# Eight-core two-layer block: first stage by halves, queries and second keys in turn through two banks, converting transfer for the experts

### Which function is being tuned?

```python
ln_out = _ln(hidden_states, ln_w, ln_b)
q  = _ln(_fp8_linear_pertensor(ln_out, wq, wq_scale, q_in_scale).reshape(b, s, g, hpg, d), qln_w, qln_b)
k  = _ln(_fp8_linear_pertensor(ln_out, wk, wk_scale, k_in_scale).reshape(b, s, g, d), kln_w, kln_b)
v  = _fp8_linear_pertensor(ln_out, wv, wv_scale, v_in_scale).reshape(b, s, g, d)
core = _gqa(q, k, v).reshape(b, s, nh * d)
qx = _ln(_fp8_linear_pertensor(ln_out, wqx, wqx_scale, qx_in_scale).reshape(b, s, g, hpg, d), qxln_w, qxln_b)
kx, vx = jnp.split(jnp.einsum('bsi,oi->bso', cond, w_kv_x), 2, axis=-1)
kx = _ln(kx.reshape(b, sc, g, d), kxln_w, kxln_b)
xout = _gqa(qx, kx, vx.reshape(b, sc, g, d)).reshape(b, s, nh * d)
catq = _div_clamp_fp8(jnp.concatenate([core, xout], axis=-1), proj_smooth)
attention = jnp.einsum('bsi,oi->bso', catq, wproj) * (proj_in_scale * proj_w_scale)
...
# experts, on the normalised rows
for e in range(E):
    h = jax.nn.silu(rin @ w1[e].T) * (rin @ w3[e].T)
    out_sorted = out_sorted + m * (h @ w2[e].T)
```

### What does the change do?

- Loads: all small parameters are one tensor, `par`, laid out by partition on the host; context and context weights are contiguous by partition, keys and values are loaded by halves, in the order in which they are used.
- The second normalisation of the rows becomes one formula on the first variance, and the high parts of both query inputs are made on VectorE.
- The first stage makes the keys of groups 0 to 3, and both halves of the values. The context keys of both halves stand on the two halves of the partitions. The keys of groups 4 to 7 are one of nine turns through the two PSUM banks of the queries, and tables give the step at which each turn is made, measured, normalised and transposed.
- The weighted values of a head come two steps after its probabilities are begun, not one. The context's probabilities are copied in one instruction of 128 rows, with the zero blocks in the values instead.
- The high parts of the experts' first weights come by a transfer from memory that converts to fp32r, issued at step 4; GpSimd makes the low parts at steps 10 to 18, and the loads of the later layers are issued in another order. The plain products that kept TensorE busy are fewer.

```diff
+    KEYS = G
+    TURNS = (0, 1, 2, 3, KEYS, 4, 5, 6, 7)
+    MADE_AT = (-1, -1, -1, 1, 4, 6, 9, 13, 17)
+    TURNED_AT = (-1, -1, 3, 7, 10, 12, 15, 19, 23)
+    STATISTICS_AT = (-1, -1, -1, 1, 3, 4, 5, 7, 9)
+    NORM_AT = (-1, -1, 0, 2, 4, 5, 6, 8, 10)
+    CAT_SLOTS = 4
+    WEIGHTED_AT = tuple(min(n + 2, NH) for n in range(NH))
+    ROUNDED_LATER, PROJECTED_LATER = 1, 2
+    LAST = NH + PROJECTED_LATER + 1
+    Q, QX, K, V = range(4)
+    KINDS = (Q, QX, K, V)
+    QS = 2 * 2 * HD
     CHUNK = 512
-    PER_CHUNK = CHUNK // HD
-    W_OUT_AFTER = 5
-
+    GH = G // 2
+    PCT = 128
+    K_BANKS, CK_BANK, V_BANKS, CV_BANKS = (2, 3), 4, (6, 7), (5, 4)
+    IN_ORDER = (Q, QX, K, V)
...
+        sp.dma_start(ctxT[:].rearrange("p k a s -> p (k a s)"), P["ctxT"]).then_inc(ctx_in, 16)
+        sp.dma_start(w_kx[:].rearrange("p k n -> p (k n)"), P["w_kx"]).then_inc(w_kx_in, 16)
+        sp.wait_ge(w_k0_in, 16)
+        sp.dma_start(w_vx[:].rearrange("p k n -> p (k n)"), P["w_vx"]).then_inc(w_vx_in, 16)
...
-        keys_in(0, w_k_in)
+        keys_in(0)
         settle()
         nc.gpsimd.affine_select(out=ident[:], in_=ident[:], compare_op=ALU.not_equal, fill=1.0, base=0,
                                 pattern=[[-1, 128]], channel_multiplier=1).then_inc(consts_ready, 1)
+        pool.wait_ge(consts_ready, 2)
+        power(x_var[:], rstd[:], x_var_ready, 1, x_rstd_ready)
         queries_in(0)
-        pool.wait_ge(consts_ready, 2)
-        nc.gpsimd.memset(pxT[:], 0.0).then_inc(blocks_zeroed, 1)
-        for i in range(2):
-            power(mv[:, :, 1], rstd[:], x_var_ready, i + 1, x_rstd_ready)
+        values_in(0)
+        keys_in(1)
         queries_in(1)
-        keys_in(1, w_v_in)
-        for g in range(2, W_OUT_AFTER):
-            queries_in(g)
+        values_in(1)
+        queries_in(2)
+        queries_in(3)
+        queries_in(4)
         output_in()
-        for g in range(W_OUT_AFTER, G):
-            queries_in(g)
+        queries_in(5)
+        queries_in(6)
+        queries_in(7)
...
+        for m in (1, 2):
+            turn_powers(m)
+            turn_normalised(m)
+        for n in range(LAST):
+            for m in placed(STATISTICS_AT, n):
+                turn_powers(m)
+                turn_normalised(m)
             beside(n)
 
     def scalar(act, beside):
-        def input_scaled(i):
+        def input_scaled(kind):
...
+        nc.scalar.dma_start(par[:], P["par"]).then_inc(params_in, 16)
...
+        for kind in (Q, QX, K):
+            input_scaled(kind)
         act.wait_ge(scales_ready, 1)
-        for i in range(3):
-            input_high(i)
+        input_high(K)
+        input_scaled(V)
         context_normalised()
...
+        input_high(V)
+        first_queries_normalised()
+        context_keys_out()
+        turn_out(0)
+        keys_normalised()
+        keys_out()
+        values_out(0)
+        turn_raw(1)
+        exponentials(0)
+        context_values_out(0)
+        values_out(1)
+        turn_out(1)
+        context_values_out(1)
+        turn_raw(2)
+        for n in range(LAST):
+            if n:
+                for m in placed(MADE_AT, 2 * n - 1):
+                    turn_raw(m)
+            if head(n + 1):
+                exponentials(n + 1)
+            for m in placed(TURNED_AT, 2 * n):
+                turn_out(m)
...
+            for i in placed(WEIGHTED_AT, n):
+                over_smooth(i)
+            if head(n):
                 probabilities_out(n)
-            if head(n - 1):
-                over_smooth(n - 1)
-            if head(n) and n < NH - 1:
-                probabilities_out(n)
+            for m in placed(MADE_AT, 2 * n):
...
+        def probabilities_out(n):
+            act.wait_ge(pT_done, n + 1)
+            wait(act, pv_done, n - 1)
+            nc.scalar.activation(pT[:, n % 2].rearrange("p k s -> p (k s)"), ps_pT, ACT.Copy)
+            nc.scalar.activation(pxT[:, n % 2], ps_pxT, ACT.Copy).then_inc(pT_ready, 1)
...
+            nc.vector.tensor_scalar(x_var[:], mv[:, :, 1], 1.0 + EPS, EPS * EPS, ALU.mult, ALU.add
+                                    ).then_inc(x_var_ready, 1)
...
+        def turn_statistics(m, t):
+            if t:
+                wait(dve, q_norm1_ready, m - 1)
+            else:
+                wait(dve, q_norm0_ready, m - 2)
+            if m:
+                dve.wait_ge(q_raw_ready, TT * (m - 1) + t + 1)
+            else:
+                dve.wait_ge(q_done, t + 1)
+            raw = q_raw[:, m % 2, t] if m else ps_q[:, t]
+            for j in range(0, 4, 2):
+                pair_statistics(q_stats[:, m % 2, t, j:j + 2], raw[:, j * HD:(j + 2) * HD])
+            variances(q_var[:, m % 2, t], q_stats[:, m % 2, t, :, 2], q_var_ready)
...
+        dve.wait_ge(params_in, 16)
+        input_parameters()
         dve.wait_ge(x_in, 16)
...
+        statistics()
         parameters()
...
+        normalised()
+        dve.wait_ge(scales_ready, 1)
+        for kind in (Q, QX):
+            input_rounded(kind)
+            input_high(kind)
+            input_low(kind)
+        input_rounded(K)
         context_statistics()
+        input_low(K)
+        input_rounded(V)
+        for t in range(TT):
+            turn_statistics(0, t)
+        context_shifts()
+        first_query_shifts()
         key_statistics(0)
-        input_low(2)
-        input_rounded(3)
-        context_shifts()
+        turn_normalised(0)
         key_statistics(1)
+        input_low(V)
         key_shifts()
         keys_normalised()
...
+        keys_out()
+        values_out(0)
+        for t in range(TT):
+            turn_statistics(1, t)
+        tops(0)
+        probabilities(0)
+        turn_normalised(1)
+        values_out(1)
+        for t in range(TT):
+            turn_statistics(2, t)
+        for n in range(LAST):
+            if head(n + 1):
+                tops(n + 1)
+            for i in placed(WEIGHTED_AT, n - ROUNDED_LATER):
+                output_rounded(i)
+            for m in placed(STATISTICS_AT, n):
+                for t in range(TT):
+                    turn_statistics(m, t)
+            if head(n + 1):
+                probabilities(n + 1)
+            for m in placed(NORM_AT, n):
+                turn_normalised(m)
...
+        def context_keys():
+            pe.wait_ge(ctx_in, 16)
+            pe.wait_ge(w_kx_in, 16)
             for kt in range(KT):
-                last = nc.tensor.matmul(ps[0:copies * SC, bank], ctxT[:, kt, 0:copies].rearrange("p a s -> p (a s)"),
-                                        w_kvx[:, kt, first:first + CHUNK], start=kt == 0, stop=kt == KT - 1)
-            return last
-
...
+        def banks_left(made, turned):
+            wait(pe, q_raw_ready, TT * (made - 1))
+            wait(pe, qT_ready, 2 * turned)
+        def turn_made(m):
+            g = TURNS[m]
+            banks_left(m, min(m, sum(at <= MADE_AT[m] for at in TURNED_AT)))
+            if g == KEYS:
+                pe.wait_ge(w_k_in[1], 16)
+                for t in range(TT):
+                    linear(ps_q[:, t], *parts(K), t, w_k[:, 1], q_done)
+                return
             pe.wait_ge(w_q_in[g], 16)
...
+            for kind, t in ((0, 0), (0, 1), (1, 0), (1, 1)) if m == 0 else ((0, 0), (1, 0), (0, 1), (1, 1)):
+                cols = slice(kind * 2 * HD, (kind + 1) * 2 * HD)
+                pe.wait_ge(xs_ready, 1 + kind)
+                linear(ps_q[:, t, cols], *parts((Q, QX)[kind]), t, w_q[:, g, :, cols], q_done if kind else None)
+        def turn_transposed(m):
+            g = TURNS[m]
+            pe.wait_ge(*((q_norm0_ready, m) if m else (q_first_ready, 1)))
+            pe.wait_ge(q_norm1_ready, m + 1)
+            banks_left(sum(at < TURNED_AT[m] for at in MADE_AT) if m > 1 else m + 1, m)
...
+        turn_made(0)
         keys()
...
+        context_keys_transposed()
+        turn_transposed(0)
+        values(0)
+        keys_transposed()
+        turn_made(1)
+        scores(0)
+        context_values(0)
+        values(1)
+        turn_transposed(1)
+        context_values(1)
+        turn_made(2)
+        for n in range(LAST):
+            if head(n + 1):
+                scores(n + 1)
+            for m in placed(TURNED_AT, 2 * n):
+                turn_transposed(m)
+            for m in placed(MADE_AT, 2 * n):
+                turn_made(m)
+            for i in placed(WEIGHTED_AT, n):
+                values_weighted(i)
+            if head(n):
                 probabilities_transposed(n)
...
+            for i in placed(WEIGHTED_AT, n - PROJECTED_LATER):
+                projected(i)
+            for m in placed(TURNED_AT, 2 * n + 1):
+                turn_transposed(m)
+            for m in placed(MADE_AT, 2 * n + 1):
+                turn_made(m)
...
+        def up_highs_in():
+            for done, count in queries_free[0]:
+                pool.wait_ge(done, count)
+            nc.gpsimd.dma_start(w_q[:].rearrange("p g k n -> p (g k n)")[:, 0:NE * KT * 2 * HID], P["up"]
```

(110 more changed lines are left out.)

718 lines of the change are left out of this document (311 added, 407 removed).

### What did one profiled run look like?

One profiled execution on the slowest core, in us unless ns is written; L12 is line 12 of the kernel. 1 busy time (PEld: TensorE's weight loads), 2 busy tenths in 40 slices (PEclk: granted clock), 3 DMA queues, 4 the chain that ended last, 5 costly groups with the idle time before them and its releaser, 6 DMA issues.

```text
span 207.3 us, 3606 instructions; the slowest of 8 cores (197.2 to 207.3 us)
## 1 busy us (share of the span) xinstructions
PE 172.1 (83%) x1122; PEld 147.8 (71%) x1122; DVE 140.8 (68%) x523; ACT 120.7 (58%) x364; POOL 64.5 (31%) x96
## 2 busy tenths in 40 slices
PE   4602199999999999999999999975499999998771
PEld 4601028876998999998998988965399986787660
DVE  2334407687789797999999674289876847486571
ACT  2007400896779998888898987872245462542310
POOL 5560004536435506060706000299500201000500
PEclk9975559999999999999999999999979999999997
DMA  4999999960039960000000000000000000000001
GB/s 76 248 249 344 348 239 170 196 217 25 0 77 388 395 155 3 0 5 0 0 2 0 3 2 3 0 0 0 0 5 0 0 0 5 0 0 3 0 2 51
DMA packets 7753, 16.63 MB, mean 80 GB/s; under 512 B 3309, under 2 KB 4918, under 8 KB 7222
## 3 DMA queue, kind: packets, MB, share of 16 engines
q0 software_dynamic: 1840, 8.39, 16.1%
q1 hardware_dynamic: 5894, 8.01, 12.5%
HBM read 18.23 MB, written 0.26 MB: 89 GB/s over the span
## 4 chain that ended last, share of the span: by engine, by line
PE 39%; DVE 18%; DMA 16%; ACT 13%; issue 5%; SPq 3%; POOL 3%; DVEq 0%; ACTq 0%
DMA a_w_kvx<-in_w_kvx 16%; PE ps L652 6%; PE ps L1667 5%; PE ps L1682 4%; ACT a_p L342 4%; PE ps L775 3%; ACT a_px L344 2%; PE ps L57 2%; DVE a_q_stats L480 2%; PE ps L748 2%; DVE work L550 2%; PE ps L659 2%; PE ps L1711 2%; PE ps L1726 2%; SPq L201 2%
## 5 line engine op out<-in xcount | busy, mean ns | idle before, releaser
L57 PE MATMUL ps<-ident 128*128 128x128 f32 x172 | 23.7, 291 | 2.8 <-POOL ident L246 2.8
L57 PEld LDWEIGHTS ps<-ident 128*128 128x128 f32 x172 | 22.3, 206 | 4.2 <-POOL ident L246 2.8
L225 POOL TENSOR_TENSOR a_q_rstd<-a_q_var,minus_half 128x8 f32<-128x8 f32 x8 | 13.4, 1674 | 35.5 <-DVE a_q_var L484 35.5
L748 PE MATMUL ps<-work 128*128 128x256 f32 x64 | 20.0, 393 | 0.0
L1667 PE MATMUL ps<-w_q,xs_parts 128*128 128x256 f32 x100 | 18.4, 312 | 1.4 <-issue 1.4
L342 ACT ACTIVATE a_p<-ps,a_top 128x256 f32<-128x256 f32 x32 | 15.3, 478 | 6.7 <-DVE a_top L559 6.5
L775 PE MATMUL ps<-a_pT,work 128*128 128x256 f32 x64 | 17.5, 396 | 1.4 <-ACT a_pxT L353 1.3
L238 POOL TENSOR_SCALAR work<-work,a_q_rstd,a_q_shift 128x128 f32<-128x128 f32 x32 | 16.1, 513 | 6.2 <-DVE a_q_shift L542 6.2
L659 PE MATMUL ps<-a_w_kvx,a_ctxT 128*64 128x512 f32 (+1 forms) x16 | 10.0, 770 | 9.6 <-DMA a_w_kvx<-in_w_kvx 9.6
L652 PE MATMUL ps<-w_q,xs_parts 128*128 128x256 f32 x128 | 17.6, 290 | 0.0
L558 DVE TENSOR_REDUCE a_top<-ps 128x1 f32<-128x256 f32 x32 | 13.4, 419 | 6.0 <-PE ps L749 5.2
(11 more groups left out here) (232 smaller groups left out, 444.9 us busy)
## 6 DMA issues: line engine op xcount, KB each, us to landing
w_q<-in_w_q POOLq DMA_DIRECT2D x8, 512.0 KB, 20.7
late_up<-in_up SPq DMA_DIRECT2D x1, 2304.0 KB, 10.6
a_w_kv<-in_w_kv POOLq DMA_DIRECT2D x2, 1024.0 KB, 15.3
a_w_kvx<-in_w_kvx SPq DMA_DIRECT2D x2, 1024.0 KB, 26.3
a_w_out<-in_w_out POOLq DMA_DIRECT2D x1, 2048.0 KB, 33.8
late_down<-in_down SPq DMA_DIRECT2D x1, 1152.0 KB, 13.0
late_w_kv<-in_a_wkv SPq DMA_DIRECT2D x1, 512.0 KB
x<-in_x SPq DMA_DIRECT2D x1, 256.0 KB, 3.0
```

Source lines behind the costliest of these rows:

```text
L57: nc.tensor.matmul(bank[:, 0:128], ident[:], ident[:], start=True, stop=True)
L225: nc.gpsimd.tensor_tensor(out, var, minus_half[0:rows, 0:columns], ALU.pow).then_inc(ready, 1)
L748: nc.tensor.matmul(ps_s[:, t, 0:S], qT[:, g % 2, 0, rows], kT[:, g, :], start=True, stop=True)
```

### What were the times without the change?

| what | us |
|---|---|
| median of 3 runs | 206.63 (203.5 to 208.66) |
| span of the profiled execution, slowest core (core 3) | 207.3 |
| spans of the 8 cores | 197.2 to 207.3 |
| busy: TensorE, VectorE, ScalarE, GpSimd | 172.1, 140.8, 120.7, 64.5 |
| chain that ended last: TensorE, VectorE, DMA, ScalarE | 39%, 18%, 16%, 13% |
| mean granted TensorE clock of core 3 | 0.943 |

### Faster or slower?

Change in run time: +2.3%.

The changed kernel takes 208.0 us (median of 4 runs, 207.8 to 208.2) where the kernel before takes 205.1 on the same chip (202.3 to 208.7): a ratio of 1.023, with an interval of 1.018 to 1.027. The ratio and its interval are taken over the faster executions of both kernels alone, since some executions of the kernel before run a few per cent longer; so it is not the quotient of these medians (1.014). The change makes the kernel slower, where 187 us and a clear gain were forecast.

What follows compares the result with a forecast made beforehand. Loads and a chain of small steps were taken to bound the kernel up to the first maxima, full VectorE and TensorE the loop. The terms summed as 206.6 - 21 + 6 - 6 + 2 = 187.6, say 187 us, range 178 to 197.

Steps and rivals of the forecast that it cites:

- first stage: Up to the first maxima of scores: packed loads and half the keys first bring them from 52.88 to about 32, 21 us earlier.
- moved work, heads 0 to 11: In the loop over heads: key turn about 3 us, second values and denser turns 2 to 3 more; 6 us given back.
- subtractions beside the heads: Steps 10 to 18: making the experts' low parts there costs VectorE about 2 us.
- behind head 13, to the end: After the heads, row sum to first down product: 6 us back, with high parts by converting transfer and low parts moved away.
- the pace of full engines: In the loop: VectorE busy 9.55 of 10 us, TensorE 10.00 of 10, so work moved out of the first stage is paid there.
- way to slower: In the loop: nine turns through two banks in ten steps, queues waiting 2.5 us a step, 25 us, 212 us; slower 0.04.

### Why was the prediction wrong?

What turned the gain into a loss is the place of GpSimd's nine subtractions, which make the low parts of the experts' weights. The change moved them beside the heads. Put back behind the heads, alone, they leave a kernel of 205.6 us instead of 208.0, 0.5% over the kernel before (interval 0.1% to 1.0%) instead of 2.3%. With eight of the nine left out it took 200.7 us, 1.7% under the kernel before (0.8% to 2.6%). They cost what they do because VectorE's scaling operations on SBUF then take 1.2 us each instead of 0.25 to 0.35, and both the next transposes and, by way of the maxima and exponentials, the next scores wait for VectorE.

The largest loss is another one, and it is only in part explained. The heads up to head 11 gave back 14 us of the 16.6 that the shorter first stage had won, so hardly anything was left to pay for the burst.

The forecast was a sum of four terms, 19 us less in all. The medians of the 8 profiled cores give 2.1 us more:

| term | forecast | measured |
|---|---|---|
| first stage | -21 | -16.6 |
| moved work, heads 0 to 11 | +6 | +14.0 |
| subtractions beside the heads | +2 | +9.0 |
| behind head 13, to the end | -6 | -4.3 |

Point by point:

- **The first stage ends about 21 us earlier.** Right in kind, 4 us too large. On the slowest profiled core the first maxima of scores came at 33.35 us instead of 52.88, so 19.5 us. But that core was the worst of the eight before: their median was 48.9, and the earliest 42.8, with TensorE's first product on the context key weights at 16.5 us on one core and at 25.3 on another. On medians the gain is 16.6. The page shows the slowest core, and what it waited for in the loads was in part its place among the cores.
- **Moved work and denser turns give back 6 us in the loop.** This step failed, by its size: from the first maxima to those of head 11 the kernel lost 14 us (54.5 to 68.5 on medians). The work itself was estimated well enough. On a core with full clock in both kernels TensorE's busy time there rose by 4.3 us, and leaving out the turn that makes the second keys gave 3.2 of the stretch (that kernel took 204.9 us). What was missing are 7.8 us of idle TensorE, and a clock that fell to half for 3.4 us before head 1 on five cores and before head 5 on three, at 1.3 to 1.7 us each time. The estimate took the loop to run at the pace of full engines, because they were full before. There queries and keys had been made ahead; the shorter first stage begins the heads with turns 1 and 2 (groups of queries on their way through two PSUM banks) unfinished, and each of these is a chain over four engines' queues (made, copied, measured, inverse deviation, normalised, transposed, copied out). With head 1's scores put ahead of the turn they stood behind, head 1 came 8 us earlier and head 11 1.4 later: the wait only moved.
- **The forecast named, as its way to slower, that nine turns in ten steps make the queues wait for each other, 2.5 us a step.** The waits came, but not in ten steps and not of that size. On a core with full clock the steps to heads 1 and 5 grew by 5.5 and 4.9 us, and TensorE idles for 2.1 and 3.0 of these; the rest is work that now stands ahead of the scores. Of the first wait, 1.3 us belong to the changed form of GpSimd's normalisation (823 ns an operation, 480 with product and sum). The kernel with product and sum took 0.4 us less in all (2.2 by the median spans of the cores), as the next wait, for ScalarE's raw copy of a later turn, stayed at 3.4 us.
- **The subtractions cost VectorE about 2 us beside the heads, and 6 come back after them.** The cost was far too small, and this turns the sign. The stretch that holds them, from head 11 to 13, grew by 9.0 us, and 7.0 of these go when all nine are moved out of it (6.1 when eight are left out). After the last head 3.6 us came back up to the first down product of the experts and 1.1 behind it. The row that should have warned was in the trace before the change: an operation on eight columns that takes 1.25 us beside a subtraction, and 0.17 without one. The same factor was not applied to the heads, where VectorE has four scaling operations, one rounding and its share of the weights' preparation in each step and was known to be nearly full. The forecast took the subtractions to be spread over steps 10 to 18, as they are written. In the trace they run back to back from 106.2 to 117.6 us. Behind the burst the clock adds about 1 us: it was 0.5 on core 7 from 117.1 to 127.3 us, and from head 13 to the sum of rows the median is 19.2 us, against 18.2 with eight subtractions left out, where the clock stayed full.
- **With the subtractions put back behind the heads** the kernel got 7.0 us back between heads 11 and 13, and lost 3.7 between the last head and the first down product and 1.6 behind it. The new place is a loss of 2.4 us against the old one, though it shortens the chain after the heads as the forecast said.

The Trainium skill, "SBUF — State Buffer", section "Who interferes with whom", has VectorE and GpSimd share one pair of ports as an exclusive lock, which scaling operations in a two-port mode take and reductions do not; the trace agrees, with 1.17 to 1.26 us for the scaling and an unchanged 0.41 us for the maxima, which read PSUM, in the middle of the burst.

What stays open: no run took away all of the 7.8 us of waits up to head 11 (most of them stand before head 5), so how they divide among the order of the queues, the raw copies and the two banks is argued and not shown. That the weights' preparation, now in the steps of heads 12 and 13, makes up what is left there (10.4 us with no subtraction in it, 8.3 before the change) was not tried either.

### What carries over to other kernels?

A first stage that ends earlier with less made is not a gain of that length: price the work still due, and also the chain of each item that was ready before and now is not, since engines that were full of prepared work are no evidence that they will be full without it. Before moving an idle engine's work beside a busy neighbour, look in the trace for what its operations do to that neighbour, and multiply by how many such operations the neighbour has in the new place; here 5.3 us after the heads were bought with 7.0 in them. A step time that is a median over cores can be one that no core has: look at the cores one by one, with their clock. And work written beside a step runs there only if something in its own queue holds it.

### What did the runs show of the hardware?

- A GpSimd operation on 128 by 128 float32 with two column operands took 823 ns as difference and product, and 480 as product and sum, with the same operands.
- The granted TensorE clock fell with the holes: 0.60 as the mean from 115 to 125 us on core 7 of the changed kernel, behind a stretch in which TensorE was busy for 6.81 of 10 us, and a pair of score products of head 14 took 1.19 us, where such a pair takes 0.59 to 0.65 at full clock. With eight subtractions left out it was 1.00 on every core between heads 11 and 13.

```profile
105.00:115.00 10.00, 6.81 (x45) 5.95 (x43) 9.83 (x17) 4.52 (x16) 9.93 (x12) 1.00 0.01 2
115.00:125.00 10.00, 6.33 (x21) 4.84 (x22) 9.42 (x33) 4.49 (x21) 2.57 (x3) 0.60 0.00 0
```

- Eight cores with the same program began the first product on the same load 9 us apart (16.5 and 25.3 us) in the kernel before. In the changed kernel their first maxima lie within 2.2 us (31.2 to 33.4).
